# Order of scores and maxima within a slot of a cross-attention kernel

### Which function is being tuned?

```python
def _L0_xattn_ref(x, xf, q_w, q_b, k_w, k_b, v_w, v_b, ln_g, ln_b, tln_g, tln_b):
    B, T, D = x.shape                 # 1, 1024, 128
    N = xf.shape[1]                   # 6404
    H = 16
    dh = D // H                       # 8
    xn = _layernorm(x, ln_g, ln_b)
    xfn = _layernorm(xf, tln_g, tln_b)
    q = (xn @ q_w + q_b).reshape(B, T, H, dh)
    k = (xfn @ k_w + k_b).reshape(B, N, H, dh)
    v = (xfn @ v_w + v_b).reshape(B, N, H, dh)
    att = jnp.einsum('bthd,bnhd->btnh', q, k) / np.float32(np.sqrt(dh))
    w = jax.nn.softmax(att, axis=2)
    return jnp.einsum('btnh,bnhd->bthd', w, v).reshape(B, T, D)

x = x + _L0_xattn_ref(_layernorm(x), ctx_768, ...)
x = x + _L0_ffn_ref(_layernorm(x), ...)   # 8 experts of rank 16 over a shared FFN, top 2 of 8
```

### Which lines change?

In each slot of heads 0 to 14 the order on TensorE becomes: score of rows 0 to 63, maximum of rows 64 to 127, maximum of rows 0 to 63, score of rows 64 to 127. In the two slots with a second unit, that unit follows in the old order. The waits go with their instructions: the wait of the second score for its exponential stands behind the maxima now, and the wait of the maxima for their reduction stands ahead of the second score.

```diff
--- before.py
+++ after.py
@@ -1270,7 +1270,7 @@
                         ins = p.transpose(bank[:, c * 128:(c + 1) * 128], a2_nat[:, c * 128:(c + 1) * 128], ident[:, :])
                 ins.then_inc(st_done, 1)
 
-            def max_unit(par, h, u):
+            def max_unit(par, h, u, rows_of=(0, 1)):
 
                 kb, c = u // 4, u % 4
                 n0, w = max_block(kb)
@@ -1287,7 +1287,7 @@
                     pe.wait_ge(S["ls_copied"], 1)
                 if h * UNITS + u >= 2:
                     pe.wait_ge(mx_done, h * UNITS + u - 1)
-                for g in range(2):
+                for g in rows_of:
                     rows = slice(KR * g, KR * (g + 1))
                     ins = p.matmul(MU[:, u % 2 * 2 + g, 0:w], q_max[par][rows, :].rearrange("r (p c) -> r c p", c=TA // 2)[:, c, :],
                                    k_op[par][rows, n0:n0 + w], start=True, stop=True)
@@ -1343,18 +1343,17 @@
             pe.wait_ge(S["v_ready"], NB)
             pe.sem_inc(pv_done, PVC)
 
-            def scores(par, h, j):
-
-                n = ring(h, j)
-                if j == 0:
+            def score(par, h, j, hf):
+
+                n = ring(h, j, hf)
+                if j == 0 and hf == 0:
                     pe.wait_ge(mrow_loaded, 32 * (h + 1))
                     pe.wait_ge(q_loaded, (h + 1) * 32)
-                for hf in range(2):
-                    rows = slice(KR * hf, KR * (hf + 1))
-                    if n + hf >= 3:
-                        pe.wait_ge(exp_done, n + hf - 2)
-                    p.matmul(ST[:, (n + hf) % 3, :], k_op[par][rows, j * 128:(j + 1) * 128],
-                             q_exp[par][rows, :], start=True, stop=True).then_inc(st_done, 1)
+                rows = slice(KR * hf, KR * (hf + 1))
+                if n >= 3:
+                    pe.wait_ge(exp_done, n - 2)
+                p.matmul(ST[:, n % 3, :], k_op[par][rows, j * 128:(j + 1) * 128],
+                         q_exp[par][rows, :], start=True, stop=True).then_inc(st_done, 1)
 
             def v_products(par, h, k, part):
 
@@ -1414,17 +1413,9 @@
 
             def head(par, h, more, carried=True):
 
-                stream = [lambda u=u: max_unit(1 - par, h + 1, u) for u in range(AHEAD, UNITS)]
+                stream = [(1 - par, h + 1, u) for u in range(AHEAD, UNITS)]
                 if more:
-                    stream += [lambda u=u: max_unit(par, h + 2, u) for u in range(AHEAD)]
-                at = 0
-
-                def some(slot):
-                    nonlocal at
-                    upto = min(-(-UNITS * (slot + 1) // (2 * PAIRS)), len(stream))
-                    while at < upto:
-                        stream[at]()
-                        at += 1
+                    stream += [(par, h + 2, u) for u in range(AHEAD)]
 
                 def behind(slot):
 
@@ -1438,8 +1429,14 @@
                         v_products(par, h, (slot - 3) // 2, (slot - 3) % 2)
 
                 for slot in range(2 * PAIRS):
-                    scores(par, h, slot)
-                    some(slot)
+                    due = [stream[at] for at in range(-(-UNITS * slot // (2 * PAIRS)), -(-UNITS * (slot + 1) // (2 * PAIRS)))
+                           if at < len(stream)]
+                    score(par, h, slot, 0)
+                    for unit in due[0:1]:
+                        max_unit(*unit, (1, 0))
+                    score(par, h, slot, 1)
+                    for unit in due[1:]:
+                        max_unit(*unit)
                     behind(slot)
                     if slot == PREP_AT and prep_of(h) is not None:
                         prep(h)
```

### What did one profiled run look like?

One profiled execution on the slowest core, in us unless ns is written; L12 is line 12 of the kernel. 1 busy time (PEld: TensorE's weight loads), 2 busy tenths in 40 slices (PEclk: granted clock), 3 DMA queues, 4 the chain that ended last, 5 costly groups with the idle time before them and its releaser, 6 DMA issues.

```text
span 1129.1 us, 25303 instructions
## 1 busy us (share of the span) xinstructions
PE 1069.8 (95%) x10329; PEld 358.8 (32%) x10329; DVE 1004.5 (89%) x1113; ACT 951.2 (84%) x1769; POOL 99.6 (9%) x174
## 2 busy tenths in 40 slices
PE   3985999999999999999999999999999999999998
PEld 1541232323232323232222222222222222334466
DVE  7899999999999999999999999999999999203643
ACT  3760899999999999999999999999999999987521
POOL 6760000000000000000000000000000000000232
PEclk9795899999999999999999999999999999999999
DMA  5432005010101010101010201010101010100000
GB/s 166 132 121 63 18 18 110 18 48 18 47 18 47 18 47 18 47 18 47 17 48 17 47 18 47 18 47 18 47 18 43 22 36 1 32 17 1 1 1 19
DMA packets 42999, 43.31 MB, mean 38 GB/s; under 512 B 23099, under 2 KB 35241, under 8 KB 42755
## 3 DMA queue, kind: packets, MB, share of 16 engines
q1 hardware_dynamic: 41931, 41.63, 14.2%
q10 hardware_dynamic: 952, 0.07, 0.1%
HBM read 32.82 MB, written 8.45 MB: 37 GB/s over the span
## 4 chain that ended last, share of the span: by engine, by line
DVE 69%; PE 24%; ACT 4%; issue 3%; DMA 0%; ACTq 0%; DVEq 0%
DVE space L999 67%; PE AC L1369 5%; PE PS L1356 3%; PE PS L1292 3%; PE PS L1591 2%; PE AC L1476 2%; ACT probs L820 1%; PE PS L1616 1%; ACT probs L763 1%; PE PS L1604 1%; PE PS L1462 1%; PE PS L1551 1%; PE PS L1238 1%; PE AC L1246 0%; DVE space L910 0%
## 5 line engine op out<-in xcount | busy, mean ns | idle before, releaser
L999 DVE TENSOR_REDUCE space<-PS 128x2 f32<-128x984 f32 (+1 forms) x832 | 915.2, 1180 | 10.5 <-PE PS L1292 10.1
L763 ACT ACTIVATE probs<-PS 128x512 f32<-128x512 f32 x1500 | 811.2, 596 | 36.6 <-PE PS L1356 26.3
L1369 PE MATMUL AC<-probs,v_head 128*32 128x256 f32 x6000 | 477.0, 391 | 0.0
L1292 PE MATMUL PS<-k_op,q_max 64*128 64x492 bf16 (+1 forms) x1664 | 321.3, 378 | 25.4 <-DVE space L999 25.0
L1356 PE MATMUL PS<-q_exp,k_op 64*128 64x512 bf16 x1500 | 302.0, 388 | 8.3 <-ACT probs L763 8.3
L1369 PEld LDWEIGHTS AC<-probs,v_head 128*32 128x32 f32 x6000 | 119.7, 108 | 260.4 <-issue 142.6
L1356 PEld LDWEIGHTS PS<-q_exp,k_op 64*128 64x128 bf16 x1500 | 75.4, 93 | 316.6 <-ACT probs L763 302.6
L1292 PEld LDWEIGHTS PS<-k_op,q_max 64*128 64x128 bf16 x1664 | 95.3, 109 | 78.0 <-DVE space L999 54.9
L820 ACT ACTIVATE probs<-PS 128x512 f32<-128x512 f32 x100 | 53.1, 603 | 9.8 <-PE PS L1462 9.3
L581 POOL TENSOR_TENSOR mparts_all<-negmax,zero 128x8 bf16<-128x8 f32 x16 | 3.2, 202 | 633.0 <-DVE negmax L1008 633.0
L848 ACT ACTIVATE k_op<-k_op 128x512 f32<-128x512 f32 x16 | 10.0, 628 | 31.7 <-DVE k_op L1173 31.7
(11 more groups left out here) (196 smaller groups left out, 447.6 us busy)
## 6 DMA issues: line engine op xcount, KB each, us to landing
k_op<-k_parts SPq DMA_DIRECT2D x30, 312.0 KB
k_op<-k_parts SPq DMA_DIRECT2D x30, 192.0 KB
k_parts<-space SPq DMA_DIRECT2D x12, 384.0 KB, 2.9
k_op<-k_parts SPq DMA_DIRECT2D x30, 96.0 KB
q_exp<-q_parts SPq DMA_DIRECT2D x34, 56.0 KB
q_parts<-space SPq DMA_DIRECT2D x7, 256.0 KB, 3.1
q_max<-q_parts SPq DMA_DIRECT2D x32, 56.0 KB
space<-in_ctx SPq DMA_DIRECT2D x1, 1632.0 KB, 8.0
```

Of the source, the lines that this page charges most:

```text
L763: s.activation(probs[:, j % PR, hf * HALF:(hf + 1) * HALF], ST[:, ring(h, j, hf) % 3, :], ACT.Exp).then_inc(exp_done, 1)
L999: v.tensor_reduce(blockmax_v[par][:, c, kb, :], MU[:, u % 2 * 2:u % 2 * 2 + 2, 0:w], axis=AX.X, op=ALU.max).then_inc(mx_done, 1)
L1292: ins = p.matmul(MU[:, u % 2 * 2 + g, 0:w], q_max[par][rows, :].rearrange("r (p c) -> r c p", c=TA // 2)[:, c, :], k_op[par][rows, n0:n0 + ...
L1369: ins = p.matmul(AC[32 * q:32 * q + VW, c0:c1], v_head[par][:, j, :], probs[:, j % PR, hf * HALF + c0:hf * HALF + c1], start=(k == 0 and p ...
```

### What were the times without the change?

| what | before |
| --- | --- |
| median of 3 runs | 1131.6 us (1131.03 to 1132.32) |
| profiled execution, time | 1130.84 us |
| profiled execution, span | 1129.1 us |
| TensorE (PE) busy | 1069.8 us, 95% |
| VectorE (DVE) busy | 1004.5 us, 89% |
| ScalarE (ACT) busy | 951.2 us, 84% |
| mean granted TensorE clock | 0.977 |

### Did it help?

The edit cost 0.59% of the run time.

The changed kernel takes 1137.42 us (median of 7 runs, 1135.71 to 1141.26), against 1131.6 us (median of 7 runs). The ratio is 1.0059, with a 95% interval of 1.0042 to 1.0076: slower by 0.6%. The forecast was 1130 us with 0.36 on faster; the time lies inside the range of 1120 to 1142 us, but the change went the other way.

A forecast was written before the change was run, and what follows sets the result against it. Three engines were taken as almost level, with VectorE's reductions filling 57.3 of 57.5 us a head and keeping their rate. A few us of its 10.5 us starvation returned, less double-slot cost, gave -1.5 us: 1130 us, range 1120 to 1142.

The forecast's parts named there:

- The slot was to stay 1.10 us: TensorE in heads 0 to 14: no matmul added or removed, 512 + 492 columns per row half, slot expected unchanged at 1.10 us.
- the sum: TensorE's time per head: fifty slots 55.0 us, two extra units about 0.3 us each, 55.6 us.
- VectorE's rate was to set the time: VectorE: 52 reductions a head, starts 1.10 us apart, plus 0.26 us head maximum fill 57.3 us; rate stays.
- The slack of 1.9 us a head: TensorE per head: 57.5 - 55.6 = 1.9 us, to absorb 0.4 us a head, mostly round the two double slots.
- A moved wait was to hold VectorE less, and to cost the second score a little: Late ScalarE holds VectorE's feed less; second score's 0.22 us is exposed when maxima wait; net about -1.5 us.
- a gain of the size that was forecast: Whole kernel: some of VectorE's 10.5 us starvation returns, less a little at double slots: about -1.5 us, 1130 us.
- The other side that was named: TensorE slots: score beside maximum overlaps worse by 0.05 us a slot, 58.1 us a head, +9 us, 1141 us; slower 0.30.

### Why was the prediction wrong?

The main cause: one row half of TensorE now begins every slot with the weight load of a maximum, which is hidden behind no matmul and takes about 109 ns where a score's takes 93 ns. The difference is that the maxima take every fourth column of their stationary operand. It made the regular slot (one with a single maximum unit and no extra wait) 1117 ns in place of 1099 ns, and for more than half of the reductions it is TensorE's slot that sets VectorE's pace. Three runs show it. With neighbouring columns as weights of the maxima the crossed kernel took 1129.69 us (ratio 0.9995 to the kernel before, 0.9985 to 1.0004). The same neighbouring columns in the kernel before, where scores begin the slot, brought nothing: 1130.32 us (1.0003, 0.9993 to 1.0014). With nothing crossed but the maxima put ahead of the scores the kernel took 1137.14 us (1.0057, 1.0042 to 1.0072), about the loss of the change itself (1.0059).

Point by point:

- **The slot was to stay 1.10 us, since each row half still streams 512 + 492 columns.** This is the step that failed. The columns are the same and both halves do run side by side, but a slot also holds one weight load per row half that nothing hides: the first after the value products, which use all rows. That it is in the open is read from the runs. Made 15 ns shorter where it comes second in the slot, the maximum's load changed nothing (1099 ns); made as much shorter where it comes first, it took the slot from 1117 to 1099 ns. Which operand is loaded first therefore decides the slot. Before, both halves opened with a score, 93 ns. Crossed, rows 64 to 127 open with a maximum, recorded with 110 ns, and their score starts 239 ns into the slot, against 222 ns with neighbouring columns, where the opening load is 93 ns (medians of the regular slots). The groups of the kernel before had both means, 93 ns and 109 ns; the sum had no term for them.

- **VectorE's rate was to set the time at 1.10 us a unit, and to stay.** Misread. VectorE's own pace is 1.090 us, seen where a unit is already waiting; in the regular stretches it follows TensorE's slot, 1.099 us before and 1.116 us after. It never looks idle there, because successive reductions of 1.18 us overlap by some 80 ns, and a later start only shrinks the overlap. Its idle time even fell, from 10.5 to 8.4 us, while the kernel got slower. The slack of 1.9 us a head that the sum gave TensorE was no slack in the slots, but mostly waiting in the few long ones.

- **The size.** Of a head's 50 slots, 42 are regular or nearly so. At 17.5 ns more each they would bring 0.73 us. In heads 1 to 6 they grew by 0.62 us together (46.28 to 46.90 us), since two small waits in them went away; the eight slots around the two double units and the start of the head fell from 11.11 to 10.95 us. The sum is 0.46 us a head; heads 8 to 13 grew by 0.53 us each, and the 15 heads together by 7.2 us. The part given back fits the gap between the two engines: TensorE, at 1117 ns, lags VectorE's 1090 ns by more, so VectorE catches up sooner (281 of 778 reductions found a unit waiting, against 372 before) and TensorE waits less for it (19.1 us of idle time before the maxima by VectorE, against 25.0 us before and 26.4 us in the crossed kernel with neighbouring columns).

- **A moved wait was to hold VectorE less, and to cost the second score a little.** These effects together are what is left once the weight load is taken out: 0.9995 of the kernel before, no difference that the times can tell. In the one trace of that kernel the head maxima lie 860.8 us apart, 2.0 us less than before, so a gain of the size that was forecast is possible but not shown. The expected time of 1130 us is that of this part alone.

- **The other side that was named: a score beside a maximum overlaps worse.** The size was of the right order (9 us were named, about 6 came), by luck, for the mechanism was not: with neighbouring columns a score beside a maximum takes 1099 ns a slot, as scores beside scores and maxima beside maxima do.

### What carries over to other kernels?

Where matmuls on row halves alternate with matmuls on the full array, look at which weight load stands first after the switch. Here it was in the open, and a load there of 110 ns in place of 93 ns made each regular slot 18 ns longer. Put the operand with the cheap load there, or lay the other out in neighbouring columns. With neighbouring columns neither order was faster than the kernel before (0.9995 crossed, 1.0003 not crossed), so here this only avoids a loss. And where the engine that the chain of waits names is never idle, compare the distance of its starts with its own pace when work is queued, before taking it for the one that sets the time: the chain put 69% on VectorE before and 78% after, though it was TensorE's slot that had grown.

### What did the runs show of the hardware?

- A bf16 weight load of 64 rows by 128 columns took 92 to 96 ns from neighbouring columns and 107 to 113 ns with a step of four elements (8 bytes); the two pairs of kernels that differ only in this show 109 and 94 ns in the mean. A score's load from neighbouring columns that began while the maxima's slow loads ran was recorded with 113 ns in the kernel after, and with 96 ns where the maxima too had neighbouring columns. The Trainium skill, page "Advanced Engine Details and Errata", section "SBUF Cachelines", states lines of 16 bytes, full performance for accesses that hit the same line, and at least two hits on a line to absorb the latency. A step of 8 bytes has two hits a line, so by that rule the load would cost the same; here it costs 15 ns more, and the measurement decides.
- Two row halves of the array do not wait for each other's place in the queue. In the crossed kernel with neighbouring columns, a score on rows 64 to 127 started 4 ns (median) before the maximum on rows 0 to 63 that the program has ahead of it, in each of 640 regular slots, and turning the order of the two in the program did not move the regular slot (1117 ns both ways). No wait for a semaphore shows in these slots; whether a matmul that waits holds back the other half was not tested. The Trainium skill, page "TensorEngine Tiling (Array Packing)", section "Key Properties", states that different tiles can load weights and multiply in parallel; the traces agree: the first matmuls of the two halves start 3 ns apart.
